# Blocks of an eight-core attention kernel reordered, and three projections made from halves

**Profile.** How to read it: one execution, slowest core, us unless ns; L and a number is a source line. 1 busy time by engine, 2 the same in 40 slices (tenths; PEclk the granted TensorE clock), 3 DMA queues, 4 the chain that set the end, 5 groups by cost and what they waited for, 6 DMA issues and landing times.

```text
span 161.8 us, 3043 instructions; the slowest of 8 cores (158.9 to 161.8 us)
## 1 busy us (share of the span) xinstructions
PE 148.7 (92%) x1127; PEld 114.5 (71%) x1127; DVE 99.0 (61%) x206; ACT 88.0 (54%) x165; POOL 76.1 (47%) x103
## 2 busy tenths in 40 slices
PE   6896898599999999999999999879989999989993
PEld 2353575367896967788888589769967675747992
DVE  0452166407996455899877876566987875323931
ACT  3063226223535329445778989955586768266520
POOL 4302977579793971991273793054996000020000
PEclk9999999999999999999999999999999999999999
DMA  5799999999999613998920000000000000000001
GB/s 88 278 295 303 348 329 300 376 336 319 347 325 324 236 68 99 290 338 216 394 97 0 0 0 4 0 0 0 0 0 6 0 0 6 0 0 0 4 0 65
DMA packets 6642, 23.43 MB, mean 145 GB/s; under 512 B 739, under 2 KB 1763, under 8 KB 5988
## 3 DMA queue, kind: packets, MB, share of 16 engines
q1 hardware_dynamic: 6628, 23.24, 44.0%
HBM read 22.98 MB, written 0.26 MB: 144 GB/s over the span
## 4 chain that ended last, share of the span: by engine, by line
PE 65%; POOL 10%; ACT 8%; DMA 7%; issue 4%; DVE 2%; SPq 2%; DVEq 0%; POOLq 0%
PE ps L475 56%; DMA ring<-in_wo 7%; POOL rowc L396 5%; POOL bvw L387 4%; ACT Kst L1029 3%; ACT gT L1024 2%; PE ps L587 2%; ACT Kst L1055 2%; PE ps L543 2%; PE ps L505 1%; PE ps L635 1%; PE ps L540 1%; SPq L302 1%; PE ps L866 1%; DVE Qst L1316 1%
## 5 line engine op out<-in xcount | busy, mean ns | idle before, releaser
L396 POOL TENSOR_TENSOR rowc<-rowc,bvw 128x256 f32<-128x256 f32 x32 | 24.2, 758 | 6.5 <-DVE hT_lo L1189 4.1
L387 POOL TENSOR_TENSOR bvw<-ring,consts 128x1024 f32<-128x1024 f32 x8 | 15.1, 1893 | 7.9 <-DMA ring<-in_wo 7.7
L475 PE MATMUL ps<-ring,ctxT 128*64 128x256 f32 x128 | 15.8, 382 | 1.1 <-DMA ring<-in_wk 1.0
L355 POOL TENSOR_TENSOR rstd<-vareps,mhalf 128x1 f32<-128x1 f32 (+1 forms) x6 | 3.6, 613 | 27.6 <-DVE vareps L1337 20.1
L1308 DVE TENSOR_REDUCE mx<-ps 128x2 fp32r<-128x640 f32 x16 | 13.0, 823 | 1.8 <-PE ps L475 1.4
L475 PEld LDWEIGHTS ps<-ring,ctxT 128*64 128x64 f32 x128 | 9.1, 136 | 6.6 <-issue 2.0
L475 PE MATMUL ps<-warm 128*128 128x512 bf16 x45 | 12.5, 422 | 1.3 <-POOL warm L339 1.3
L475 PE MATMUL ps<-ring,vT 128*64 128x256 f32 x64 | 8.6, 389 | 3.7 <-DMA ring<-in_wo 3.7
L1066 ACT ACTIVATE plat<-ps 128x512 f32<-128x512 f32 x16 | 8.7, 596 | 4.6 <-PE ps L475 4.6
L1024 ACT ACTIVATE gT<-ps,consts 128x256 f32<-128x256 f32 x16 | 7.4, 475 | 4.8 <-PE ps L475 4.4
L475 PE MATMUL ps<-w_hi,gT_hi 128*128 128x256 f32 x32 | 9.3, 290 | 0.7 <-DVE gT_lo L1259 0.7
(11 more groups left out here) (186 smaller groups left out, 425.4 us busy)
## 6 DMA issues: line engine op xcount, KB each, us to landing
ring<-in_wq SPq DMA_DIRECT2D x8, 514.0 KB, 19.4
ring<-in_wk SPq DMA_DIRECT2D x8, 512.0 KB, 19.8
ring<-in_wv SPq DMA_DIRECT2D x8, 512.0 KB, 19.3
ring<-in_wo SPq DMA_DIRECT2D x8, 512.0 KB, 19.1
ring<-in_wmlp SPq DMA_DIRECT2D x4, 1024.0 KB, 12.7
l1w<-in_l1w SPq DMA_DIRECT2D x1, 1024.0 KB, 13.7
rows_bc<-in_rows SPq DMA_DIRECT2D x4, 128.0 KB, 12.6
x_sb<-in_x SPq DMA_DIRECT2D x1, 256.0 KB, 4.0
```

What stands on the lines that cost most here:

```text
L355: nc.gpsimd.tensor_tensor(rstd[:, tile], vareps[:, tile], mhalf[:].unsqueeze(1).broadcast_to([P, count, 1]), ALU.pow).then_inc(sem("rstd_d ...
L387: nc.gpsimd.tensor_tensor(bvw[:], wring(g, "o").rearrange("p (h d) -> p h d", d=D), const("biasv", g * GH, (g + 1) * GH).unsqueeze(2).broa ...
L396: nc.gpsimd.tensor_tensor(rowc[:, g // NG], rowc[:, g // NG], bvw[:, h], ALU.add).then_inc(sem("rowc_done"), 1)
L475: return pe.matmul(o, w, r, start=start, stop=stop, **k)
```

**Old kernel.**

| | us |
|---|---|
| measured, median of 3 (lowest, highest) | 164.0 (163.1, 164.4) |
| profiled execution, its own time | 163.62 |
| its span on the slowest core | 161.8 |
| TensorE (PE) busy | 148.7, 92% |
| VectorE (DVE) busy | 99.0, 61% |
| ScalarE (ACT) busy | 88.0, 54% |
| GpSimd (POOL) busy | 76.1, 47% |

**Task.**

```python
# x: 256 rows x 256 per core; ctx: 64 rows x 256; H = 16 heads of K = 128; F = 1024
for layer in (1, 2):                       # two cross attentions
    h = layer_norm(x)
    qh, kh, vh = h @ wq + bq, ctx @ wk + bk, ctx @ wv + bv     # then bias_k, bias_v appended
    x = x + softmax(qh @ kh.T / sqrt(128)) @ vh @ wo + bo
lat = x + gelu(layer_norm(x) @ w_fc1 + b_fc1) @ w_fc2 + b_fc2
# a latent attention over 64 context rows (masked) and the 256 latents, 16 heads of 16
q = lat @ q_w + q_b
k, v = split(concat([ctx, lat]) @ kv_w + kv_b)
a = softmax(mask(q @ k.T / 16)) @ v @ out_w + out_b + lat
out = gelu(rmsnorm(a) @ mlp_w1 + mlp_b1) @ mlp_w2 + mlp_b2 + lat
```

**Modification.**

- E(1) moves from behind Tkv(3) to before C(2), and Tw(1) moves up between the two halves of A(2); ScalarE and VectorE make the halves of group 1's key fold and its softmax earlier.
- On GpSimd, split_bias(2) and split_bias(3) run between two halves of adds, as split_bias(1) did.
- X and R become two fp32r products of 512 columns each, from halves of x (ScalarE and VectorE) and of the rows (split_rows, on GpSimd).
- The latent keys, queries and values become three fp32r products each. GpSimd splits their weights, ScalarE and VectorE split the turned latents.
- In both MLPs the last two blocks of fc2 run tile by tile. The second output tile is stored from ScalarE's queue, the first from SyncE's.

```diff
@@ -328,9 +334,8 @@
 ...
-            for qt in range(QT):
-                sp.wait_ge(sem("out_made"), qt + 1)
-                sp.dma_start(out_dram[:, qt, :], out_sb[:, qt, :]).then_inc(sem("out_done"), 16)
+            sp.wait_ge(sem("out_made"), 1)
+            sp.dma_start(out_dram[:, 0, :], out_sb[:, 0, :]).then_inc(sem("out_done"), 16)
             sp.wait_ge(sem("out_done"), 16 * QT)
@@ -396,18 +401,29 @@
 ...
+            def split_rows(layer):
+
+                pool.wait_ge(sem("rowc_done"), GH * NG * (layer + 1))
+                wait(pool, "rows_mm", layer)
+                nc.gpsimd.tensor_copy(rowc_hi[:], rowc[:, layer]).then_inc(sem("rowc_hi_done"), 1)
+                pool.wait_ge(sem("rowc_hi_done"), layer + 1)
+                nc.gpsimd.tensor_tensor(rowc_lo[:], rowc[:, layer], rowc_hi[:].bitcast(F32), ALU.subtract
+                                        ).then_inc(sem("rowc_lo_done"), 1)
+
             pool.wait_ge(sem("pool_const"), 1)
+            pool.wait_ge(sem("ident_done"), 1)
+            nc.gpsimd.tensor_copy(ident_r[:], ident[:]).then_inc(sem("ident_r_done"), 1)
             root(0)
 ...
             pool.wait_ge(sem("bo_in"), 16)
-            products(0); adds(0); products(1); adds(1, 0); split_bias(1); adds(1, 1); products(2); adds(2); split_bias(2)
-            products(3); adds(3); split_bias(3); products(4); adds(4); split_bias(4); products(5); adds(5); products(6)
+            products(0); adds(0); products(1); adds(1, 0); split_bias(1); adds(1, 1); products(2); adds(2, 0); split_bias(2); adds(2, 1)
+            products(3); adds(3, 0); split_bias(3); adds(3, 1); split_rows(0); products(4); adds(4); split_bias(4); products(5); adds(5); products(6)
             root(1)
 ...
             pool.wait_ge(sem("hTl_done"), DC * LAYERS)
-            adds(6); split_bias(6); products(7); adds(7); split_bias(7)
+            adds(6); split_bias(6); products(7); adds(7); split_bias(7); split_rows(1)
             low_first(0); low_first(1); low_first(2)
@@ -442,7 +458,12 @@
 ...
                                           ident[:].rearrange("p (i r) -> p i r", r=PAIR_ROWS)).then_inc(sem("stacker_done"), 1)
-            nc.gpsimd.tensor_copy(ident_r[:], ident[:]).then_inc(sem("ident_r_done"), 1)
+            pool.wait_ge(sem("l1w_in"), 16)
+            for i in range(3):
+                nc.gpsimd.tensor_copy(l1w_hi[:, i], l1w[:, i]).then_inc(sem("l1w_hi_done"), 1)
+                pool.wait_ge(sem("l1w_hi_done"), i + 1)
+                nc.gpsimd.tensor_tensor(l1w_lo[:, i], l1w[:, i], l1w_hi[:, i].bitcast(F32), ALU.subtract
+                                        ).then_inc(sem("l1w_lo_done"), 1)
             pool.wait_ge(sem("fc2_mm"), QT)
@@ -496,7 +517,10 @@
 ...
                                      ctxT[:, c, :], w[:, :, e, c, :], c == 0, c == DC - 1)
-                ins.then_inc(sem("kv_mm" if kinds[-1] == "v" else "k_first_mm"), 1)
+                if kinds[-1] == "v":
+                    ins.then_inc(sem("kv_mm"), 1)
+                elif g == 0:
+                    ins.then_inc(sem("k_first_mm"), 1)
@@ -613,15 +637,18 @@
 ...
-                pe.wait_ge(sem("x_in"), 16)
-                for qt in range(QT):
-                    mm(ps[:, AV, qt * D:(qt + 1) * D], ident[:], x_sb[:, qt, :], qt == 0, False, skip_group_check=True)
+                pe.wait_ge(sem("x_lo_done"), 1)
+                pe.wait_ge(sem("ident_r_done"), 1)
+                for n, part in enumerate((x_hi, x_lo)):
+                    mm(ps[:, AV, :], ident_r[:], part, n == 0, False, skip_group_check=True)
 ...
-                pe.wait_ge(sem("rowc_done"), GH * NG * (layer + 1))
-                for qt in range(QT):
-                    mm(ps[:, AV, qt * D:(qt + 1) * D], ones[:], rowc[:, layer], False, False, skip_group_check=True)
+                pe.wait_ge(sem("rowc_lo_done"), layer + 1)
+                for part in (rowc_hi, rowc_lo):
+                    ins = mm(ps[:, AV, :].rearrange("p (t d) -> p t d", t=QT), ones_r[:],
+                             part[:].unsqueeze(1).broadcast_to([P, QT, D]), False, False, skip_group_check=True)
+                ins.then_inc(sem("rows_mm"), 1)
@@ -655,8 +682,8 @@
 ...
             A(1); E(0); Tkv(1); X(); Bk(1); C(1)
-            A(2); Ft(0); Tw(1); Tkv(2); C(2); Bk(2)
-            A(3); Gv(0); Tw(2); Tkv(3); E(1); C(3); Bk(3); E(2); Tw(3)
+            A(2, "k"); Tw(1); A(2, "v"); Ft(0); Tkv(2); E(1); C(2); Bk(2)
+            A(3); Gv(0); Tw(2); Tkv(3); C(3); Bk(3); E(2); Tw(3)
             A(4); Ft(1); E(3); Tkv(4); Gv(1); Ft(2); Bk(4)
@@ -702,7 +729,7 @@
 ...
-                def fc2(f):
+                def fc2(f, tiles=range(QT)):
                     if f == 0:
@@ -710,14 +737,13 @@
 ...
                     pe.wait_ge(sem("gTl_done"), n * FC + f + 1)
-                    for qt in range(QT):
+                    for qt in tiles:
                         rows = slice(qt * P, (qt + 1) * P)
 ...
                             ins.then_inc(sem("fc2_mm"), 1)
-
@@ -731,8 +757,11 @@
 ...
                             fc1(f, m, FC1_PASSES)
-                    if f >= AHEAD:
+                    if AHEAD <= f < FC + AHEAD - 2:
                         fc2(f - AHEAD)
+                for qt in range(QT):
+                    for f in range(FC - 2, FC):
+                        fc2(f, (qt,))
@@ -747,11 +776,15 @@
 ...
                         ins.then_inc(sem("lat_t_mm"), 1)
-            pe.wait_ge(sem("latT_done"), DC)
+            products = ((l1w_hi, latT_hi), (l1w_lo, latT_hi), (l1w_hi, latT_lo))
+            pe.wait_ge(sem("l1w_lo_done"), 2)
             for m in range(DC):
-                for bank, w, made in ((KB[m], kw, "kk_mm"), (QB[m], qw, "q_mm")):
-                    for c in range(DC):
-                        ins = mm(ps[:, bank, 0:Q], w[:, c, m * P:(m + 1) * P], latT[:, c, :], c == 0, c == DC - 1)
+                for bank, i, made in ((KB[m], 1, "kk_mm"), (QB[m], 0, "q_mm")):
+                    for n, (w, l) in enumerate(products):
+                        if n != 1:
+                            pe.wait_ge(sem("latTl_done" if n else "latTh_done"), DC)
+                        for c in range(DC):
+                            ins = mm(ps[:, bank, 0:Q], w[:, i, c, m * P:(m + 1) * P], l[:, c, :], (n, c) == (0, 0), (n, c) == (2, DC - 1))
                     ins.then_inc(sem(made), 1)
@@ -785,8 +818,10 @@
 ...
                     pe.wait_ge(sem("qst_done"), 1)
-                for c in range(DC):
-                    ins = mm(ps[:, VB, u * D:(u + 1) * D], latT[:, c, u * P:(u + 1) * P], vw[:, c, :], c == 0, c == DC - 1)
+                    pe.wait_ge(sem("l1w_lo_done"), 3)
+                for n, (w, l) in enumerate(products):
+                    for c in range(DC):
+                        ins = mm(ps[:, VB, u * D:(u + 1) * D], l[:, c, u * P:(u + 1) * P], w[:, 2, c, :], (n, c) == (0, 0), (n, c) == (2, DC - 1))
                 if u == QT - 1:
@@ -815,8 +850,6 @@
 ...
                 pe.wait_ge(sem("mx_done"), QT * (i + 1))
-                if i == 0:
-                    pe.wait_ge(sem("ident_r_done"), 1)
                 for qt in range(QT):
@@ -983,15 +1016,17 @@
 ...
             A_(warm_act[:], ones[:, 0:1], ACT.Exp)
+            act.wait_ge(sem("x_in"), 16)
+            A_(x_hi, x_sb[:].rearrange("p t d -> p (t d)"), ACT.Copy).then_inc(sem("x_hi_done"), 1)
             act.wait_ge(sem("k_first_mm"), 1)
 ...
             A_(kv_raw[:, 0, GH * T:], ps[:, KV, GH * T:], ACT.Copy).then_inc(sem("kvraw_done"), 1)
-            bias_out(0); wk_hi(0); vw_hi(0); kv_out(1); exp(0); fold_out(1); vw_hi(1)
-            kv_out(2); pt_hi(0); bias_out(1); wk_hi(1); vw_hi(2); fold_out(2)
-            kv_out(3); bias_out(2); wk_hi(2); vw_hi(3); exp(1); fold_out(3); bias_out(3); wk_hi(3); exp(2)
+            bias_out(0); wk_hi(0); vw_hi(0); kv_out(1); exp(0); fold_out(1); vw_hi(1); bias_out(1); wk_hi(1)
+            kv_out(2); pt_hi(0); vw_hi(2); exp(1); fold_out(2)
+            kv_out(3); bias_out(2); wk_hi(2); vw_hi(3); fold_out(3); bias_out(3); wk_hi(3); exp(2)
             kv_out(4); pt_hi(1); exp(3); pt_hi(2); fold_out(4)
@@ -1034,8 +1069,9 @@
 ...
             A_(warm_act[:], ones[:, 0:1], ACT.Exp)
-            act.wait_ge(sem("lat_t_mm"), 1)
-            A_(latT[:, 0, :], ps[:, LATB[0], 0:Q], ACT.Copy).then_inc(sem("latT_done"), 1)
+            for m in range(DC):
+                act.wait_ge(sem("lat_t_mm"), m + 1)
+                A_(latT_hi[:, m, :], ps[:, LATB[m], 0:Q], ACT.Copy).then_inc(sem("latTh_done"), 1)
             for m in range(DC):
@@ -1091,6 +1127,8 @@
 ...
             mlp(1, ACT.Gelu_apprx_tanh)
+            act.wait_ge(sem("out_made"), QT)
+            act.dma_start(out_dram[:, 1, :], out_sb[:, 1, :]).then_inc(sem("out_done"), 16)
@@ -1197,13 +1235,15 @@
 ...
             turned(0, VWB, "k", "k_first_turned", 1, kT, bkd[:], "kT_done")
+            dve.wait_ge(sem("x_hi_done"), 1)
```

(19 more changed lines are left out.)

**Forecast.** TensorE, busy for 92% of the span, was taken as the bound. Gains of 1.5 + 0.4 + 1.0 + 0.7 + 0.3 = 3.9 us, less 0.8 for new waits, gave 3.1, so 160.9 us, range 159.5 to 162.7.

**Effect.** Slower: a run takes 0.97% more time than it did.

The changed kernel took 165.0 us (median of 4 runs, 164.3 to 166.4) against 163.6 us (162.5 to 164.4) for the kernel before, a ratio of 1.0097 with a 95% interval of 1.0056 to 1.0138: slower, by about 1%. The forecast was 160.9 us. Some executions of a kernel fall into a slower state of the chip, and all times, ratios and counts from here on are of the other executions alone. In the profiled executions the slowest core is core 7 both times.

The account below looks back on a forecast made before the run.

Parts of the forecast that it names:

- all new waits: Deduction of 0.8 us for waits the tighter order opens: wo of group 3 and GpSimd's extra splits.
- the sentence on the other side: First MLP: GpSimd's passes, some 8 us, hold up VectorE, E(1) blocks C(2); 164.8 us; chance of slower 0.04.
- the 1.5 us of gain for E(1): Before group 2's value fold: E(1), some 1.7 us, moves into TensorE's 2.49 us idle for wo; 1.5 us saved.
- The wait for GpSimd's bias: Before Tw(2): halved adds put two additions less ahead of split_bias(2), removing a wait of 0.40 us.
- R: Four whole products, 2.1 us, become four fp32r products of 512 columns, about 1.0 us; 1.0 us saved.
- The latent products as three fp32r ones: Latent keys, queries, values: about 1.1 us saved, less 0.4 for ScalarE making both rounded halves; 0.7 us.
- The two queues of the stores: Kernel end: two stores that took 0.82 us to issue in one queue are issued from two; 0.3 us saved.
- The new end of fc2: Reordered fc2 ends in the MLPs: a wash, no gain or loss counted.

**Why the prediction was wrong.**

**The main cause.** The change has GpSimd split the weights of the latent keys, queries and values: three casts and three subtractions of 128x512, some 6 us, in the middle of the first MLP. There VectorE makes a rounded half (a cast) and a remainder (a subtraction) of every block in SBUF, and its passes wait for GpSimd's subtractions. Remainders of 0.42 us took 1.40 to 1.46 us on the slowest core (on the others the waits fell on the casts instead, up to 1.38 us for 0.29). Those six passes added to the kernel before, with nothing reading their results, took the time from 163.4 us, measured in the same session, to 165.6; the changed kernel without them, its latent products whole, took 162.75 us against its own 165.0. The same split added in 24 short passes cost 0.2% (an interval that includes zero) in place of 1.35%: what counts is the length of the single pass, since each VectorE pass can be made to wait for one. The page SBUF — State Buffer of the Trainium skill, section "Who interferes with whom", says that the two engines share one pair of SBUF ports under an exclusive lock, and that a VectorE instruction with two SBUF inputs contends with a GpSimd one that reads SBUF. For VectorE's 2-port modes, which a cast can enter, the same section of the Trainium skill says that whichever issues first has the pair for its whole instruction and the other is blocked. The trace agrees: the remainder that began at 102.21 us ended at 103.67, and the subtraction that had begun at 102.11 ended at 103.39. The cast on core 0 did the same (99.47 to 100.85 us, beside a subtraction from 99.36 to 100.70); that it ran in such a mode no run here shows.

**The step that failed.** The prediction took off only 0.8 us for all new waits, the load of group 3's wo and the new GpSimd passes together, and put "VectorE is held up beside them in the first MLP" into the sentence on the other side, with 164.8 us for it, near the 165.0 that was measured. By themselves the six passes measured 2.2 us. The second failed step, the 1.5 us of gain for E(1), follows below. GpSimd's idle time near 100 us had looked free. But in that stretch ScalarE takes 1.26 us for a block of the MLP, VectorE 0.29 + 0.42, so VectorE has only about 0.5 us to spare, less than one subtraction of GpSimd (1.28 to 1.39 us). The kernel before had shown the same thing already: its remainder of a 128x128 block (k_lo) took 1.05 us beside a GpSimd cast of 1.03 us and 0.29 us alone.

```profile
107.71 1.03 POOL L455 CAST Qst<-ident 32x1024 fp32r<-32x1024 f32 x1
107.84 1.05 DVE L1279 TENSOR_TENSOR k_lo<-kctx,k_hi 128x128 fp32r<-128x128 f32 x1
...
109.06 0.29 DVE L1279 TENSOR_TENSOR k_lo<-kctx,k_hi 128x128 fp32r<-128x128 f32 x1
```

**The clock added to it on some cores.** With remainders late, TensorE stood idle 1.06 and then 0.78 us between blocks (0.91 and 1.14 on core 7); on cores 2 and 7 the granted clock then fell to half, 1.2 GHz in place of 2.4. The changed kernel on core 2, where the clock falls, first TensorE's waits and then two stretches:

```profile
101.38 0.39 PE L496 MATMUL ps<-w_hi,gT_hi 128*128 128x256 f32 x1 [1.06 <-DVE gT_lo L1299]
...
103.13 0.39 PE L496 MATMUL ps<-w_hi,gT_hi 128*128 128x256 f32 x1 [0.78 <-DVE gT_lo L1299]
```

```profile
102.00:104.00 2.00, 1.22 (x9) 1.02 (x9) 1.90 (x6) 1.96 (x3) 0.47 (x1) 0.91 0.00 0
104.00:106.00 2.00, 2.00 (x11) 2.00 (x11) 0.64 (x2) 0.58 (x2) 0.00 (x0) 0.50 0.00 0
```

The columns are the length, then the busy time of PE, PEld, DVE, ACT and POOL, the granted clock, and DMA. Each product of that stretch comes after 0.21 us instead of 0.12. Core 2 has the same two waits as core 0, where the clock stays full, and its first MLP takes 13.2 us against 12.1; so the clock costs some 1.2 us, and the 1.6 us lost on core 0 are 2.9 us on core 7. The time is that of the slowest core, and in all four timed runs of the changed kernel the slowest core was one with a lowered mean clock (0.99 or less). Counting each core of each run, 12 of 32 had one in the changed kernel, 11 of 24 in the kernel before with the six passes added, and 15 of 248 in the kernel before. With the latent products whole it was none of 80, but 4 of 64 once the old order of groups 1 and 2 was put back as well; with the 24 short passes it was 1 of 72. So the long passes make such falls frequent and are not their only cause. The page TensorE: Matmul & The Clock Gate (the Trainium skill, section "What's actually happening") says that the share of clock pulses passed depends on how busy TensorE has been; the trace agrees in part, since the fall follows the two gaps on core 2, while the same gaps on core 0 brought none.

**E(1) into the idle time, 1.5 us: nothing came.** The prediction had the logits of group 1, E(1), run for nothing in TensorE's idle time before group 2's value fold, C(2). Two readings were wrong. The idle 2.49 us there was that of the slowest core alone; the other seven had 0.9 to 1.3 us. And about 0.9 us of it is the time in which VectorE adds the bias to the turned values. E(1) had covered the same wait of group 3, so moving it filled one gap and opened the other (0.89 us before the value fold of group 3, C(3)). Besides, the turn of group 1's key fold, Tw(1), now earlier, needs GpSimd's split of group 1's bias, which on the slowest core had ended at 26.0 us before the change. The changed kernel's timeline of TensorE on core 7, which answers to the first lines read before:

```profile
27.55 0.38 PE L564 MATMUL ps<-ident,bias_col 128*2 128x128 f32 x2 [1.94 <-POOL bias_col L385]
...
30.49 0.48 PE L496 MATMUL ps<-WK_hi,hT_hi 128*128 128x256 f32 x2
...
32.32 1.08 PE L496 MATMUL ps<-ring,vT 128*64 128x256 f32 x8
...
37.46 0.38 PE L564 MATMUL ps<-ident,bias_col 128*2 128x128 f32 x2
```

Tw(1) waits 1.94 us (on cores 6 and 7, where wo comes late to GpSimd; 0.6 to 1.2 us on the others), E(1) runs from 30.49 us instead of ending by 30, and the value fold of group 2 begins 2.25 us later than before (32.32 against 30.07). With and without the new order, latent products whole, the ratios were 0.9952 and 0.9962, so the order gained nothing. From the start of group 1's value fold to that of group 3's, with the same blocks in both, TensorE took, in one profiled execution of each and with latent products whole, 14.5 to 15.7 us with the new order and 13.3 to 14.1 with the old: in this stretch the new order costs over a microsecond.

**The terms that came, whole or in part.** The wait for GpSimd's bias before the turn of group 2's key fold, 0.40 us, is gone, and so is one of 0.46 to 1.14 us before group 3's that cores 0, 1 and 3 had. For R, the rows of the bias value as fp32r products, on core 0 the time from the turns ahead of R(0) to the second product behind it went from 1.43 us (53.49 to 54.92) to 1.02 us (52.94 to 53.96), 0.4 a layer, 0.8 where 1.0 was forecast. The latent products as three fp32r ones gave 0.35 us (27.5 to 27.2 us from the second latent tile to the last row maximum), half of the 0.7 forecast. Groups of TensorE by shape in the changed kernel:

```profile
L496 PE MATMUL ps<-latT_hi,l1w_hi 128*128 128x256 f32 x8 | 1.7, 291 | 0.7 <-ACT latT_hi L1074 0.7
...
L496 PE MATMUL ps<-rowc_hi,ones_r 128*128 128x512 f32 x2 | 1.0, 480 | 0.0
```

Keys and queries are 24 products in 2.9 us as summed, but the sum took whole ones at 3.7 us of busy time, where from the first to the next group's they take 3.4 (107.73 to 111.10). The two queues of the stores gave 0.1 to 0.2 us of the 0.3 forecast. The new end of fc2, called a wash, cost 0.3 us in the first MLP: nine products in place of six follow the last remainder, and without the GpSimd passes the stretch is 10.8 us against 10.5.

So the change as a whole holds a gain of some 0.7 us, shown by the kernel with whole latents (163.4 to 162.75), and a loss of 2.3 us (162.75 to 165.0) that comes with the GpSimd passes and outweighs the 0.35 us that they were for.

**What to carry to other kernels.**

Work moved to an idle GpSimd isn't free while VectorE runs over SBUF: hold the length of one GpSimd pass against the slack that VectorE has for each block, and cut the pass or move it, before counting idle time. A wait read on the slowest core is compared with the other cores first, and a block moved into a gap must be checked for the gap that it covered where it stood. A stall on the critical chain can cost nearly twice where TensorE's clock then falls (1.6 us and 2.9 us here).

**What the runs showed that I had not expected.**

- Six GpSimd passes that nothing reads cost 2.2 us (163.4 to 165.6), about a third of their own length of 6 us; cut into 24 passes, spread over 10.6 us on GpSimd, they cost 0.2%.
- The two engines fall into step. On seven cores of the changed kernel the cast waited (1.22 to 1.38 us) and the remainder took 0.71, on core 7 the remainder waited; a pair took 1.9 to 2.1 us either way.
- The same gaps of 1.06 and 0.78 us left the clock full on cores 0, 1, 3, 4, 5 and 6 and halved it on core 2. What tells them apart stays open.
